# The mixture's routed experts: six of eight batches computed from listed, gathered rows instead of densely

### What does this kernel compute?

```python
    def _L1_ffn_ref(u, centroids, expert_biases, Wr, br, Ws, bs):
        raw_scores = jnp.einsum('bsd,ed->bse', u, centroids)
        s = jax.nn.softmax(raw_scores + expert_biases, axis=-1)
        topk_vals, topk_idx = jax.lax.top_k(s, TOP_K)
        g_topk = jnp.sum(jax.nn.one_hot(topk_idx, N_r, dtype=s.dtype) * topk_vals[..., None], axis=-2)
        xe = jnp.einsum('bsd,eod->bseo', u, Wr) + br
        routed = jnp.einsum('bse,bseo->bso', g_topk, xe)
        shared = (jnp.einsum('bsd,eod->bso', u, Ws) + jnp.sum(bs, axis=0)) / N_s
        return u + routed + shared
    ...
    x = x + _L0_xattn_ref(_layernorm(x, axis=-1), ctx_1024, ...)
    x = x + _L0_ffn_ref(_layernorm(x, axis=-1), L0_ffn_gate_w, L0_ffn_W1, L0_ffn_W2, L0_ffn_W3)
    x = x + _L1_xattn_ref(_layernorm(x, axis=-1), ctx_1024, L1_xattn_Wq, L1_xattn_Wkv, L1_xattn_Wc)
    x = x + _L1_ffn_ref(_layernorm(x, axis=-1), L1_ffn_centroids, L1_ffn_expert_biases, L1_ffn_Wr, L1_ffn_br, L1_ffn_Ws, L1_ffn_bs)
    return x
```

### What was edited?

The first six batches are no longer computed densely. Their fronts run one after the other, each with its shared experts; the rows u go to DRAM. On the way every row gets, for each of its two experts, its rank among the rows of that expert (two small triangular products and a running count), and from that a place in a list of 39 tiles of 128 rows, 16 of them the experts' first tiles and 23 handed out as needed. The list is inverted by products of one-hot marks, GpSimd gathers the rows of each tile from DRAM, TensorE turns them and multiplies them with that tile's expert (for the 23 later tiles the expert's number is read into a TensorE register), the outputs go to DRAM, and GpSimd gathers two outputs for each row back, which VectorE weighs and adds. The last two batches stay dense; their 16 quads (pairs of experts) are put before, between and behind the 20 pairs of tiles. Buffers of memory attention serve again. Of the diff (the rest is renamed helpers, tile declarations and small arithmetic on the list):

```diff
+                    "exps": (exps_done, PAIRS * BATCHES), "rows": (near_filled, near[TURN, LAST] + 1),
+                    "context": (near_filled, near[BEST, LAST] + 1), "outputs": (added, 2 * BATCHES)}
...
+    LISTED = 6
+    DENSE = BATCHES - LISTED
+    NT = LISTED * TT
+    BLOCKS = LISTED * SEQ // P
+    CHUNKS = 2
+    WIDE = E * BLOCKS // CHUNKS
+    TILES = (2 * LISTED * SEQ + E * (P - 1)) // P
+    MORE = TILES - E
+    STEPS = (TILES + 1) // 2
+    AHEAD = len(rows_in)
+    ADDS = 2 * QUADS * TT
+    FRONT_QUADS, EVERY = 4, 4
+
...
+    dense_quads = [(d, q) for d in range(DENSE) for q in range(QUADS)]
+    during = {i: dense_quads[FRONT_QUADS + i // EVERY] for i in range(EVERY - 1, STEPS, EVERY)}
+    after = dense_quads[FRONT_QUADS + len(during):]
...
+        def rank_rows(n):
+            pe.wait_ge(either_done, n + 1)
+            pe.wait_ge(s_emptied, marks[RANK, n])
+            nc.tensor.matmul(ps_rank[:, 0, :], triangle[:, :], either[:, 0, :], start=True, stop=True)
+            nc.tensor.matmul(ps_rank[:, 1, :], triangle[:, :], either[:, 1, :], start=True, stop=False)
+            nc.tensor.matmul(ps_rank[:, 1, :], ones[:, :], either[:, 0, :], start=False, stop=True)
+            for k in range(TT):
+                mm = nc.tensor.matmul(ps_count, ones[:, :], either[:, k, :], start=(k == 0), stop=(k == TT - 1))
+            mm.then_inc(s_filled, 1)
+
...
+        def invert(n):
+            pe.wait_ge(marked, n + 1)
+            if n == 0:
+                pe.wait_ge(*released["exps"])
+            for k in range(2):
+                for t in range(TT):
+                    for ch in range(CHUNKS):
+                        mm = nc.tensor.matmul(ps_list[ch], its_block[:, n, k, t, ch * WIDE:(ch + 1) * WIDE], its_row[:, n, k, t, :],
+                                              start=(n == 0 and k == 0 and t == 0), stop=(n == LISTED - 1 and k == 1 and t == TT - 1))
+            mm.then_inc(inverted, 1)
+
+        def list_tokens():
+            pe.wait_ge(listing_done, 1)
+            pe.wait_ge(picked, 1)
+            pe.wait_ge(s_emptied, marks[TOKENS, 0])
+            for ch in range(CHUNKS):
+                mm = nc.tensor.matmul(ps_tokens, listing[0:WIDE, ch, :], picks[0:WIDE, ch, :], start=(ch == 0), stop=(ch == CHUNKS - 1))
+            mm.then_inc(s_filled, 1)
+
...
+        def turn_pair(i):
+            to = (ps_t, ps_c)[i % 2]
+            if i == 0:
+                pe.wait_ge(t_emptied, len(turns))
+                pe.wait_ge(xc_done, BATCHES)
+            if i >= 2:
+                pe.wait_ge(rows_split, i - 1)
+            here = tiles_of(i)
+            pe.wait_ge(rows_loaded[i % AHEAD], 16 * sum(len(tiles_of(m)) for m in range(i % AHEAD, i + 1, AHEAD)))
+            for k in range(len(here)):
+                for dc in range(DC):
+                    mm = nc.tensor.transpose(to[:, dc, k * P:(k + 1) * P], rows_in[i % AHEAD][:, k, dc * P:(dc + 1) * P], c.ident[:, :])
+            mm.then_inc(rows_turned, 1)
+
+        def expert_pair(i):
+            pe.wait_ge(rows_split, i + 1)
+            if i >= 2:
+                pe.wait_ge(y_copied, i - 1)
+            for k, t in enumerate(tiles_of(i)):
+                if t < E:
+                    matrix = wr_hl[:, :, :, t, :]
+                else:
+                    if t == E:
+                        pe.wait_ge(owners_done, 1)
+                    e = pe.value_load(owner_i[0:1, bass.ds(t - E, 1)], min_val=0, max_val=E - 1)
+                    matrix = wr_hl[:, :, :, bass.ds(e, 1), :].rearrange("p l c e d -> p l c (e d)")
+                for dc in range(DC):
+                    for r, m in PRODUCTS:
+                        mm = nc.tensor.matmul(ps_y[i % 2][:, k, :], part_hl[i % 2][:, r, dc, k * P:(k + 1) * P], matrix[:, m, dc, :],
+                                              start=(dc == 0 and r == m), stop=(dc == DC - 1 and r == LO))
+            mm.then_inc(y_filled, 1)
+
...
+        def rest():
+            for s in range(LISTED + 1):
+                turn_attended(s + 1)
+                if s:
+                    turn_normed(s)
+                project(s + 1)
+                if s:
+                    score_rows(s)
+                    turn_probs(s)
+                if listed(s):
+                    rank_rows(s)
+                shared(s)
+                if 1 <= s < LISTED:
+                    invert(s - 1)
+                if s == LISTED - 1:
+                    invert(s)
+                    list_tokens()
+            n = BATCHES - 1
+            turn_normed(n)
+            pair_of_experts(*dense_quads[0])
+            score_rows(n)
+            for d, q in dense_quads[1:FRONT_QUADS]:
+                pair_of_experts(d, q)
+            turn_probs(n)
+            shared(n)
+            turn_pair(0)
+            for i in range(STEPS):
+                if i + 1 < STEPS:
+                    turn_pair(i + 1)
+                expert_pair(i)
+                if i in during:
+                    pair_of_experts(*during[i])
+            for d, q in after:
+                pair_of_experts(d, q)
+
...
+        def pair_high(i):
+            act.wait_ge(rows_turned, i + 1)
+            if i >= 2:
+                act.wait_ge(y_filled, i - 1)
+            w = len(tiles_of(i)) * P
+            nc.scalar.copy(part_hl[i % 2][:, HI, :, 0:w], (ps_t, ps_c)[i % 2][:, :, 0:w]).then_inc(rows_hi, 1)
+
+        def copy_outputs(i):
+            act.wait_ge(y_filled, i + 1)
+            if i >= 2:
+                act.wait_ge(y_stored[i % 2], 16 * (i // 2))
+            here = len(tiles_of(i))
+            nc.scalar.activation(y[i % 2][:, 0:here, :], ps_y[i % 2][:, 0:here, :], ACT.Copy, scale=1 / LIFT).then_inc(y_copied, 1)
+
...
+        def place(n):
+            dve.wait_ge(s_filled, marks[RANK, n] + 1)
+            nc.vector.tensor_tensor(rank[:, :, :], ps_rank, before[n % 2][:, :].unsqueeze(1).to_broadcast([P, TT, E]), ALU.add).then_inc(chain, 1)
+            nc.vector.tensor_tensor(before[(n + 1) % 2][:, :], ps_count, before[n % 2][:, :], ALU.add).then_inc(s_emptied, 1)
+            dve.wait_ge(chain, next(link))
+            for k in range(2):
+                ins = nc.vector.tensor_tensor(ranked[:, k, :, :], rank[:, :, :], chosen[:, n, k, :, :], ALU.mult)
+            ins.then_inc(chain, 1)
+            dve.wait_ge(chain, next(link))
+            nc.vector.tensor_reduce(ranks[:, n, :, :], ranked[:, :, :, :], AX.X, ALU.add).then_inc(placed, 1)
+            dve.wait_ge(placed, n + 1)
+            nc.vector.tensor_scalar(blocks[:, n, :, :], ranks[:, n, :, :], 1 / P, -(P - 1) / (2 * P), ALU.mult, ALU.add).then_inc(chain, 1)
+            dve.wait_ge(chain, next(link))
+            nc.vector.tensor_scalar(blocks[:, n, :, :], blocks[:, n, :, :], ROUND, None, ALU.add).then_inc(chain, 1)
+            dve.wait_ge(chain, next(link))
+            nc.vector.tensor_scalar(blocks[:, n, :, :], blocks[:, n, :, :], -ROUND, None, ALU.add).then_inc(chain, 1)
+            dve.wait_ge(chain, next(link))
+            nc.vector.scalar_tensor_tensor(in_rows[:, n, :, :], blocks[:, n, :, :], -float(P), ranks[:, n, :, :],
+                                           ALU.mult, ALU.add).then_inc(chain, 1)
+            next(link)
+            nc.vector.scalar_tensor_tensor(virtual[:, :, :], chosen_at[:, n, :, :], float(BLOCKS), blocks[:, n, :, :],
+                                           ALU.mult, ALU.add).then_inc(blocked, 1)
+
...
+        def mark(n):
+            if n == 0:
+                dve.wait_ge(*released["context"])
+            dve.wait_ge(blocked, n + 1)
+            for k in range(2):
+                nc.vector.tensor_tensor(its_row[:, n, k, :, :], row_numbers[:, :].unsqueeze(1).to_broadcast([P, TT, P]),
+                                        in_rows[:, n, k, :].unsqueeze(2).to_broadcast([P, TT, P]), ALU.is_equal)
+                for t in range(TT):
+                    ins = nc.vector.tensor_scalar(its_block[:, n, k, t, :], vb_numbers[:, :], virtual[:, k, t:t + 1],
+                                                  own[:, n * TT + t:n * TT + t + 1], ALU.is_equal, ALU.mult)
+            ins.then_inc(marked, 1)
+
...
+        def combine(n):
+            dve.wait_ge(pairs_loaded[n % 2], 16 * 2 * TT * (n // 2 + 1))
+            for k in range(2):
+                if k:
+                    dve.wait_ge(combined, 2 * n + 1)
+                for t in range(TT):
+                    ins = nc.vector.scalar_tensor_tensor(sums[:, n, t, :], pairs_in[n % 2][:, k, t, :], gates[:, n, k, t:t + 1],
+                                                         sums[:, n, t, :], ALU.mult, ALU.add)
+                ins.then_inc(combined, 1)
...
-                step(Turn(0, n))
+            for s in range(LISTED + 1):
+                low_part(ATT, s + 1, att_hl)
+                if s:
+                    low_part(ROWS, s, u_hl)
+                add_and_measure(s + 1)
+                if s:
+                    choose(s)
+                normalise(s + 1)
```

(240 more changed lines are left out.)

451 lines of the change are left out of this document (289 added, 162 removed).

### What did one profiled run look like?

The page is one execution under the profiler, slowest core; times in us unless marked ns, Lnnn a source line. Parts: engine busy times, 40 slices in busy tenths (PEclk is TensorE's granted clock), DMA queues, the critical chain, the costliest instruction groups (busy, mean ns, idle before and its releaser), DMA issues. The chain is left out here.

```text
span 1258.2 us, 26393 instructions
## 1 busy us (share of the span) xinstructions
PE 1047.9 (83%) x9394; PEld 733.3 (58%) x9394; DVE 885.7 (70%) x2448; ACT 613.2 (49%) x1228; POOL 581.8 (46%) x782
## 2 busy tenths in 40 slices
PE   4987778897389961899999999972688879999998
PEld 2655545454168861688888888861345434555553
DVE  5578878798227747578777887732799766777776
ACT  2276767676345511576667776632387660000000
POOL 4267765343416661577777777747552100000100
PEclk8699999899789975899999999995699799999999
DMA  7443335332001224477777777515332100000000
GB/s 210 135 119 106 100 93 158 96 103 77 13 18 35 76 76 172 184 248 243 250 261 244 254 244 253 193 49 162 101 110 59 42 6 1 18 9 9 10 9 17
DMA packets 111158, 143.56 MB, mean 114 GB/s; under 512 B 12259, under 2 KB 95478, under 8 KB 108086
## 3 DMA queue, kind: packets, MB, share of 16 engines
q1 hardware_dynamic: 106774, 130.86, 32.3%
q0 software_dynamic: 4256, 11.02, 3.0%
HBM read 110.71 MB, written 30.93 MB: 113 GB/s over the span
## 5 line engine op out<-in xcount | busy, mean ns | idle before, releaser
L1922 PE MATMUL moe_ps_u<-moe_x_hl,moe_up_hl 128*128 128x256 f16 x1932 | 219.0, 275 | 4.5 <-DVE moe_x_hl L2013 3.8
L1922 PEld LDWEIGHTS moe_ps_u<-moe_x_hl,moe_up_hl 128*128 128x128 f16 x1932 | 189.1, 99 | 31.0 <-DVE moe_x_hl L2013 4.4
L2201 PE MATMUL mem_ps_t<-wr_hl,mix_u_hl 128*128 128x512 f16 x768 | 173.1, 381 | 0.0
L546 ACT ACTIVATE dec_probs<-dec_ps_t 128x768 f32<-128x768 f32 (+1 forms) x128 | 117.2, 917 | 51.6 <-PE dec_ps_t L445 49.9
L2344 DVE SCALAR_TENSOR_TENSOR mix_acc<-mem_ps_t,mix_shares,mix_acc 128x256 f32<-128x256 f32 x256 | 110.3, 477 | 39.4 <-PE mem_ps_t L2201 39.0
L2201 PEld LDWEIGHTS mem_ps_t<-wr_hl,mix_u_hl 128*128 128x128 f16 x768 | 75.1, 98 | 83.8 <-issue 1.9
L2023 DVE SCALAR_TENSOR_TENSOR moe_mid<-moe_ps_u,moe_mid 128x256 f32<-128x256 f32 x161 | 68.4, 425 | 71.7 <-ACT moe_mid L1974 71.4
L2092 POOL TENSOR_TENSOR moe_mid_hl<-moe_mid,moe_mid_hl 128x256 f16<-128x256 f32 x161 | 109.2, 679 | 12.9
L1934 PE MATMUL moe_ps_y<-moe_down_hl,moe_mid_hl 128*128 128x256 f16 x966 | 109.0, 273 | 0.0
L1974 ACT ACTIVATE moe_mid<-moe_ps_u 128x256 f32<-128x256 f32 x161 | 61.8, 384 | 93.2 <-PE moe_ps_u L1922 92.4
L2090 POOL CAST moe_mid_hl<-moe_mid 128x256 f16<-128x256 f32 x161 | 75.6, 470 | 64.6 <-DVE moe_mid L2023 55.3
(11 more groups left out here) (288 smaller groups left out, 2001.7 us busy)
## 6 DMA issues: line engine op xcount, KB each, us to landing
moe_up_in<-in_moe_w SPq DMA_DIRECT2D x23, 1792.0 KB, 7.5
moe_down_in<-in_moe_w SPq DMA_DIRECT2D x23, 896.0 KB, 4.6
dec_q_dram<-dec_q_hl SPq DMA_DIRECT2D x48, 128.0 KB, 2.2
dec_k_dram<-dec_k_hl SPq DMA_DIRECT2D x48, 128.0 KB, 2.0
dec_q_st<-dec_q_dram SPq DMA_DIRECT2D x64, 96.0 KB, 2.6
dec_k_st<-dec_k_dram SPq DMA_DIRECT2D x64, 96.0 KB, 2.6
ys<-moe_y SPq DMA_DIRECT2D x23, 256.0 KB, 7.8
moe_raw<-in_mix_wr SPq DMA_DIRECT2D x16, 256.0 KB, 7.9
```

The lines of the kernel that those rows point to most:

```text
L546: nc.scalar.activation(probs[p % 4][:, :, 0:w], ps_t[p % 2][:, :, 0:w], ACT.Exp, scale=SCALE).then_inc(exps_done, 1)
L1922: mm = nc.tensor.matmul(bank[:, m, :], up_hl[t.slot][:, w, m, dc, f * P:(f + 1) * P], x_hl[t.slot][:, x, dc, :], start=(dc == 0 and w == x ...
L2201: mm = nc.tensor.matmul(ps_e[fill % RING][:, :, :], u_hl[t.slot][:, r, dc, k * P:(k + 1) * P], wr_hl[:, m, dc, 2 * q:2 * q + 2, :], start= ...
```

### How fast was the old version?

| what | value |
| --- | --- |
| median of 3 runs | 1260.74 us (1260.22 to 1266.59) |
| the profiled execution | span 1258.2 us, mean granted TensorE clock 0.919 |
| TensorE matmul / VectorE / ScalarE / GpSimd busy in the span | 83% / 70% / 49% / 46% |
| 1129 to 1156 us, 27 us in the mixture: TensorE / VectorE / ScalarE / GpSimd busy, clock | 26.55 / 19.70 / 2.04 / 2.17 us, 1.00 |
| 880 to 960 us, memory attention: TensorE / VectorE busy, clock | 61.12 / 69.72 of 80 us, 0.83 |
| turning of the first batch's shares (TensorE), the last instruction of its front | begins at 1036.75 us |

### Did it help?

Slower: a run takes 1.7% more time than it did.

| what | before | after |
| --- | --- | --- |
| median | 1262.62 us (4 runs) | 1284.5 us (1283.16 to 1285.92, 4 runs) |
| ratio to before | | 1.0167, 95% interval 1.0140 to 1.0194 |
| profiled execution: span, mean granted clock | 1258.2 us, 0.919 | 1281.4 us, 0.889 |
| mixture, from 1042 us (where memory attention ends in both traces, to within 1 us) to the end | 216.2 us | 239.4 us |

A forecast was written before the change was run, and what follows sets the result against it. TensorE was taken as the mixture's bound, busy 26.55 of 27 us. The terms 1038 + 115 + 17 + 71 + 34 gave 1275 us of span against 1258; the prediction was 1274 us, range 1242 to 1305.

The forecast's parts named there:

- the removed work had hidden the fronts: Mixture: the six dense batches' products removed, 130 us of TensorE's work, had the fronts hidden in them.
- The 13.5 us read for a front alone: Mixture: one front alone was said to take 13.5 us from turning to shares.
- The start of the mixture at 1038 us: Where the eight batches begin after memory attention: put at about 1038 us.
- Fronts at 105 us: First part of the mixture: seven steps at an estimated 15.5 us, short first and last step, 105 us.
- 10 us more for the clock: Added to the seven steps, with TensorE busy about half the time; memory attention had clock 0.83.
- The last front with four quads at 17 us: After the seven steps: the last front beside four dense quads, 17 us.
- Tiles at 71 us: Tile stretch: 20 pairs 42 us, five quads between them 13.5, reading 23 expert numbers perhaps 15; 71 us.
- The end at 34 us: After the last tile: copy and store 3.5 us, 24 gathers of 0.95, landing 2.9, adding and storing 5.
- The rival of the prediction: Mixture: full clock, 14 us a step, expert numbers read while the array is busy: 1240 us; faster had chance 0.24.

### Why the prediction of a slower kernel came out, and where its terms missed

The prediction was 1274 us with a range of 1242 to 1305, slower; 1284.5 us was measured. The main cause: the routed products that were taken away, 130 us of TensorE, were the cover of the fronts, and kept its clock up. With them alone left out of six batches, and nothing put in their place, the kernel before fell by only 41 us (1222.7 us, against 1263.5 for the kernel before run beside it). The new work costs more than that: gathering and multiplying the tiles 42 us and gathering their outputs back 21 us (the changed kernel without the gathers back took 1263.2 us, without the tiles too 1221.1). 63 spent for 41 gained is the 22 us of loss.

Three of these kernels were run once, and each time also holds the stages ahead of the mixture, which end at different times from run to run: the last TensorE product of memory attention began at 1037.6 to 1043.8 us in the traces. From that product to the end of the span, each kernel's trace shows:

| kernel | us |
| --- | --- |
| before | 217.8 |
| before, without six batches' routed experts | 180.9 |
| the same, TensorE's gaps filled with unused products | 151.7 |
| changed | 239.9 |
| changed, TensorE's gaps in the fronts filled | 218.1 |
| changed, without the gathers back | 218.4 |
| changed, without the gathers back and the tiles | 176.5 |

Counted so, the removal gained 37 us, and fronts with ranking, marking and list came out 4 us shorter than the bare fronts of the kernel before; the tiles cost 42 us and the gathers back 21 to 22: again 22 us of loss.

Where the other 93 of the 130 us went: with TensorE kept busy by unused products in every gap, so that the granted clock stayed at 1.00, the kernel without six batches' experts took 1196.1 us, and its mixture 29 us less than without the unused products. So 29 us are the clock, and 64 the bare chain itself: a batch that took 27 us with its dense products takes 16.0 us without them at full clock, 20.7 at 0.50 to 0.59, and not 27 less 21.6. In the changed kernel the clock costs about 22 us: with its gaps filled it took 1261.8 us, ratio to before 0.9985 (0.9965 to 1.0006). The lower clock alone thus decides between slower and level, and so do the gathers back, without which it is level too (ratio 1.0005, 0.9983 to 1.0026). What keeps the change from being a gain is that the fronts stand bare and the tiles and gathers spend the rest.

The direction came out for the reason that was given; that the size came so near is in part luck. The terms added up to 1275 us of span, and 1281.4 was measured: start 4 us more, fronts 1 more, last front 4 more, tiles 14 less, end 12 more.

Point by point:

- That the removed work had hidden the fronts: right, shown by the kernel without it. The 13.5 us read for a front alone came from one that ran amid memory attention's last step, yet the size holds: a bare front with its shared experts took 16.0 us at full clock.
- The start of the mixture at 1038 us: it was 1042 in the traces of both kernels. The step read the turning of the first batch's shares (1036.75 us) as the end of memory attention, which still had its last output to make.
- Fronts at 105 us, and 10 us more for the clock, taken from attention's clock of 0.83: the sum, 115, met 116.2 us, but by luck: two errors cancel. The clock was 0.71 on average and at 0.50 just where it mattered, for the shared experts. With TensorE's gaps filled and the clock at 1.00 the seven steps took 96 us at 13.9 a step, not 105 at 15.5, so the clock's price was 20 us here, not 10.
- The last front with four quads at 17 us: 20.8 us, at a clock of 0.83. The first quad's 12 products took 3.87 us, a later one's 2.75; TensorE then waited 1.7 us for the shares, which VectorE made only after adding up the quads, and the last shared experts took 4.6 us instead of 3.1.
- Tiles at 71 us: 56.6 us. A pair of tiles with known experts follows every 1.75 us and not 2.1, and reading two expert numbers adds 0.86 us (2.61 us a pair), so 23 reads cost about 10 us, not 15.
- The end at 34 us: 45.8 us. The gathers were priced at their busy 0.95 us, but came every 1.25 us (0.30 x 24 = 7 us), as the trace before already showed; the first began 4.6 us after the last tile's product and not 3.5, two of them waited 2.2 us in all for VectorE to free their buffer, and adding and storing after the last landing took 7.0 us, not 5. TensorE, done at 1259.3 us, was idle for the last 22.1.
- The rival of the prediction, fronts at full clock and 14 us a step, for 1240 us: with the clock held the steps did come down to 13.9 us, and the tiles took 57 us, near the 56 that this rival gave them (not because the reads were hidden, but because a pair is cheaper). Yet the kernel took 1261.8 us: in that trace the end was 12 us longer than summed, and the mixture began at 1044 us, not 1038.

The Trainium skill, in "TensorE: Matmul & The Clock Gate", section "What's actually happening", says that TensorE's clock stands at half unless recent activity releases it. The trace agrees: in the changed kernel the clock read 0.62 and 0.50 while TensorE waited 5 us for VectorE, and 1.00 through all seven steps when the gaps were filled.

### What carries over to other kernels?

Before taking work from the busiest engine, look at what is hidden under it: the saving is the length of the step with the work minus the length of the chain that then stands bare, at the clock that is granted to a half-idle TensorE (here 27 us against 20.7, where full clock would have given 16.0), and that bare kernel can be timed at once by leaving the work out. A gather stage that only starts after the last product needs equally long work beside it; here seven dense quads covered half of it. Price a row of gathers by the distance of their starts in a trace, not by their busy time. Unused products only brought the changed kernel back to level; whether useful work in the same gaps, such as dense quads, would make it a gain was not tried.

### What was not expected of the hardware?

Some of VectorE's small multiplications stretched when GpSimd's addition of 128x512 ran beside them. In five steps of the changed kernel's timeline the multiplication of 128x32 took 0.96 us instead of 0.19 and ended together with GpSimd's instruction, as here:

```profile
1080.35 1.26 POOL L2857 TENSOR_TENSOR mix_base<-mix_xc,mix_u 128x512 f32<-128x512 f32 x1 [1.32 <-DVE mix_u L2599]
1080.49 0.17 DVE L2642 RECIPROCAL mix_recip<-mix_exp_sum 128x2 f32<-128x2 f32 x1
1080.69 0.96 DVE L2644 TENSOR_TENSOR mix_probs<-mix_probs,mix_recip 128x32 f32<-128x32 f32 x1
```

It lies on the chain of the fronts, 0.77 us in the step shown. The Trainium skill's "SBUF — State Buffer", section "Who interferes with whom", says that a VectorE instruction with two inputs from SBUF contends with a GpSimd instruction that reads SBUF; the trace agrees, the reciprocal with its one input beside it took its usual 0.17 us. One input alone did not always spare an instruction, though: a multiplication by a constant, which overlapped the addition of a later batch and ended with it to within 0.1 us, took 1.86 us, and 0.18 us in the last batch with no addition beside it.

```profile
1152.20 1.86 DVE L2653 TENSOR_SCALAR mix_shares<-mix_probs 128x32 f32<-128x32 f32 x1
1152.73 1.28 POOL L2857 TENSOR_TENSOR mix_base<-mix_xc,mix_u 128x512 f32<-128x512 f32 x1
```

Moving GpSimd's addition was not tried.
